# First-layer norms moved to ScalarE, late weights used three steps later, transfers in another order

**Profile.** One profiled execution on the slowest core, in us unless ns is written; L12 is line 12 of the kernel. 1 busy time (PEld: TensorE's weight loads), 2 busy tenths in 40 slices (PEclk: granted clock), 3 DMA queues, 4 the chain that ended last, 5 costly groups with the idle time before them and its releaser, 6 DMA issues.

```text
span 1109.4 us, 21330 instructions
## 1 busy us (share of the span) xinstructions
PE 1047.2 (94%) x7339; PEld 958.0 (86%) x7339; DVE 840.2 (76%) x1696; ACT 675.8 (61%) x1899; POOL 518.8 (47%) x634
## 2 busy tenths in 40 slices
PE   7678999899899799999999999999999999999997
PEld 6568789789778688888899999999999999899997
DVE  6587787887767668887777777778777777777776
ACT  3676666766665445555666666666666666555554
POOL 5474775675685000007844444443444443588200
PEclk9899999999999999999999999999999999999999
DMA  6836756756764286624544564445545543333130
GB/s 210 233 109 203 184 164 204 205 166 205 188 206 149 91 253 179 220 82 157 173 139 140 157 193 152 148 135 159 161 140 177 154 157 99 109 102 93 65 115 19
DMA packets 140778, 171.85 MB, mean 155 GB/s; under 512 B 11264, under 2 KB 103808, under 8 KB 139776
## 3 DMA queue, kind: packets, MB, share of 16 engines
q1 hardware_dynamic: 137312, 161.96, 48.4%
q0 software_dynamic: 3072, 8.39, 2.4%
q10 hardware_dynamic: 288, 0.13, 0.0%
HBM read 122.01 MB, written 48.43 MB: 154 GB/s over the span
## 4 chain that ended last, share of the span: by engine, by line
PE 62%; DVE 15%; POOL 7%; DMA 6%; ACT 5%; issue 3%; SPq 2%; DVEq 0%; POOLq 0%; ACTq 0%
PE ps_m L1712 26%; PE ps_s L1712 9%; PE ps_t L1712 7%; PE ps_b L1712 4%; DMA d_w_head<-parts 3%; POOL d_xs L1341 3%; PE ps_t L1867 2%; PE ps_c L1867 2%; PE ps_c L1712 2%; ACT probs L510 2%; DVE neg_max L800 2%; PE ps_b L858 2%; DMA d_q_scr<-sT 2%; DVE pT L804 1%; PE ps_m L858 1%
## 5 line engine op out<-in xcount | busy, mean ns | idle before, releaser
L1712 PE MATMUL ps_m<-xTa,w_qk 128*128 128x512 f32 x768 | 199.0, 398 | 4.2 <-DVE v L1528 1.6
L1459 ACT ACTIVATE probs_a<-ps_s,neg_max_a 128x256 f32<-128x256 f32 x256 | 117.8, 472 | 139.6 <-DVE neg_max_a L1676 139.6
L1712 PEld LDWEIGHTS ps_m<-xTa,w_qk 128*128 128x128 f32 x768 | 136.8, 188 | 34.7 <-issue 5.4
L510 ACT ACTIVATE probs<-ps_s,neg_max 128x128 f32<-128x128 f32 (+1 forms) x256 | 104.7, 420 | 59.4 <-DVE neg_max L800 58.1
L1676 DVE TENSOR_REDUCE neg_max_a<-ps_s 128x2 f32<-128x512 f32 x128 | 87.8, 690 | 43.3 <-PE ps_s L1712 41.7
L1358 POOL CAST we_down<-raw_down_e 128x256 fp32r<-128x256 f32 x47 | 18.7, 397 | 207.8 <-DMA raw_down_e<-in_we_down 207.8
L1712 PE MATMUL ps_m<-w_v,xTa 128*128 128x256 f32 x768 | 106.1, 288 | 0.0
L1712 PE MATMUL ps_s<-kTa,qTa 128*128 128x256 f32 x768 | 102.9, 283 | 0.3 <-DVE kTa L1498 0.2
L1712 PE MATMUL ps_t<-pTa,v 128*128 128x256 f32 x762 | 102.8, 284 | 0.0
L1712 PEld LDWEIGHTS ps_s<-kTa,qTa 128*128 128x128 f32 x768 | 96.7, 192 | 1.0 <-DVE kTa L1498 0.7
L1712 PEld LDWEIGHTS ps_t<-pTa,v 128*128 128x128 f32 x762 | 96.2, 191 | 0.1
(11 more groups left out here) (261 smaller groups left out, 2793.9 us busy)
## 6 DMA issues: line engine op xcount, KB each, us to landing
w_qk<-d_w_head SPq DMA_DIRECT2D x64, 512.0 KB, 3.9
raw_up<-in_we_up SPq DMA_DIRECT2D x47, 352.0 KB, 3.6
d_w_head<-parts SPq DMA_DIRECT2D x128, 128.0 KB, 2.8
raw_down_e<-in_we_down SPq DMA_DIRECT2D x47, 256.0 KB, 2.9
codes<-in_w_codes SPq DMA_DIRECT2D x64, 128.0 KB
q<-d_q_scr SPq DMA_DIRECT2D x28, 256.0 KB, 5.6
scales<-in_w_scales SPq DMA_DIRECT2D x48, 128.0 KB
d_xs<-zeros SPq DMA_DIRECT2D x16, 384.0 KB, 6.0
```

The costliest lines, as they stand in the source:

```text
L510: last = act.activation(probs[:, g % 3, a * w:(a + 1) * w], ps_s[g % 2][:, a * w:(a + 1) * w], ACT.Exp, bias=neg_max[:, g % 2, a:a + 1], s ...
L1459: last = act.activation(probs[:, s, t, :], ps_s[s][:, t * SEQ:(t + 1) * SEQ], ACT.Exp, bias=neg_max[:, s, t:t + 1], scale=1.0, accum_out=s ...
L1712: last = pe.matmul(out, lhs[i], rhs[j], start=start and n == 0, stop=stop and n == 2, skip_group_check=True)
```

**Starting point.**

- median of 3 runs: 1109.38 us
- profiled execution: time, span: 1111.17 us, 1109.4 us
- PE busy, whole span: 1047.2 us (94%)
- DVE, ACT, POOL busy: 840.2 (76%), 675.8 (61%), 518.8 us (47%)
- 20 to 30 us: PE, DVE, ACT, POOL busy of 10.00: 4.48, 5.26, 1.38, 7.34 us; DMA share 0.83
- 30 to 40 us: the same, and granted clock: 7.22, 3.86, 5.93, 2.13 us; DMA 1.02; PEclk 0.66
- 225 to 250 us: the same, of 25.00: 24.13, 22.42, 16.45, 17.90 us; DMA 0.51

**Reference program.**

```python
# x: (8, 256, 256) float32
xn = layernorm(x)                                    # (x - mean) / sqrt(var + 1e-5), over the last axis
x = x + attention0(xn) + ffn0(xn)                    # first layer
xn = layernorm(x)
x = x + attention1(xn) + experts1(xn)                # second layer: 16 heads of 128, top 2 of 16 experts + shared

def attention0(x):                                   # 16 heads of 16, one k and one v for all heads, causal
    q, k, v = split(x @ Wqkv.T + b)
    return softmax(mask(q @ k.T / 4)) @ v @ out_w.T + out_b

def ffn0(x):                                         # hidden 704, integer weights
    W = lambda wq, s: (wq - 128) * s[:, None]
    return (silu(x @ W(gate).T) * (x @ W(up).T)) @ W(down).T
```

**Modification.** The scale and shift of a norm, (x - mean) * rstd, become x * rstd + shift in every norm but those of the first turn's input: VectorE computes shift = -mean * rstd (one column per tile), ScalarE applies it with a scale and a bias per row. The late weights (down, out, shared experts, router) are taken up from step 8 in place of 5. SyncE issues the store of the scaled q scales, ahead of the gate weights; stores both parts of q of the first sequence ahead of the second's; moves the first chunk behind the first sequence's q load, the second chunk into the late weights, the second sequence's q load to step 0 and the next input load to step 3.

```diff
@@ -133,6 +133,7 @@
     mv = sb("mv", [P, 2 * TP, 2])
     var_eps = sb("var_eps", [P, 2 * TP])
     rstd = sb("rstd", [P, 2 * TP])
+    shifts = sb("shifts", [P, 2 * TP])
     minus_half = sb("minus_half", [P, 2 * TP])
     vf = sb("vf", [P, 2, 2, HD0])
     neg_max = sb("neg_max", [P, 2, 4])
@@ -260,7 +261,7 @@
     late_parts = [(raw_o[:], [w[:] for w in w_o]), (raw_s2[:], [w[:] for w in w_s2]),
                   (raw_gw[:], [w_gate1[:, :, i * EXPERTS:(i + 1) * EXPERTS] for i in range(2)]),
                   *[(raw_s13[:, c, :], [w[:, c, :] for w in w_s13]) for c in range(DC)]]
-    OUT_WEIGHTS, LATE_AT, LATE_LOADS = 1, 5, 6
+    OUT_WEIGHTS, LATE_AT, LATE_LOADS = 1, 8, 6
 
     own = sem("dve_own")
     x_half, x_got = sem("x_half"), sem("x_got")
@@ -275,6 +276,7 @@
     q3_rest = sem("q3_rest")
     cleared = sem("cleared")
     rstd_ok = sem("rstd_ok")
+    shift_ok = sem("shift_ok")
     ln_done = sem("ln_done")
     item_full = Signal(sem("item_full"))
     item_act = Signal(sem("item_act"))
@@ -336,13 +338,16 @@
         def load_x(p):
             sp.dma_start(x_in[:, p % 2, :, :], dram["x"].rearrange("(u t p) n -> u p t n", t=TP, p=P)[p]).then_inc(x_got, 16)
 
+        def store_rows(s, c):
+            sp.dma_start(dram["q_scr"][s, c].rearrange("i p t -> p i t"),
+                         q_both[:, :, c, s * SEQ:(s + 1) * SEQ].bitcast(F32)).then_inc(q_out[s], 16)
+
         def store_q(p, c):
             sp.wait_ge(item_done.sem, item_done.at(0, number["q", p, c] + 1))
             if p:
                 sp.wait_ge(q3_got[1], 64 * p)
             for s in range(2):
-                sp.dma_start(dram["q_scr"][s, c].rearrange("i p t -> p i t"),
-                             q_both[:, :, c, s * SEQ:(s + 1) * SEQ].bitcast(F32)).then_inc(q_out[s], 16)
+                store_rows(s, c)
 
         def load_q(p, s):
             sp.wait_ge(q_out[s], 16 * DC * (p + 1))
@@ -377,6 +382,9 @@
                 .then_inc(landed, 16)
         for dst, name, landed in ((raw_qkv, "w_qkv", qkv_in), (small, "small", qkv_in), (raw_gate, "w_gate", gate_up_in),
                                   (raw_up, "w_up", gate_up_in)):
+            if name == "w_gate":
+                sp.wait_ge(scaled, 1)
+                sp.dma_start(every_scale(dram["q_scales"]), q_scales[:]).then_inc(scales_out, 16)
             sp.dma_start(dst[:], dram[name]).then_inc(landed, 16)
         sp.dma_start(ob[:], dram["out_b"].partition_broadcast(P)).then_inc(ob_in, 16)
         sp.wait_ge(scales_out, 16)
@@ -384,17 +392,18 @@
             load_chunk(n)
         for i in range(2):
             sp.sem_inc(w_out[i].sem, 32)
-        for c in range(DC):
-            store_q(0, c)
+        for s in range(2):
+            for c in range(DC):
+                sp.wait_ge(item_done.sem, item_done.at(0, number["q", 0, c] + 1))
+                store_rows(s, c)
+        load_q(0, 0)
         chunk(0)
-        load_q(0, 0)
-        load_q(0, 1)
-        chunk(1)
         late_loads = [(raw_down, "w_down"), (raw_o, "w_o"), (raw_s2, "w_s2"), (raw_gw, "w_gw"), (raw_s13, "w_s13")]
         for dst, name in late_loads:
             sp.dma_start(dst[:], dram[name]).then_inc(late_in, 16)
+            if name == "w_o":
+                chunk(1)
         sp.dma_start(s_down[:], dram["s_down"].rearrange("(a n) -> a n", a=1).partition_broadcast(P)).then_inc(late_in, 16)
-        load_x(1)
         sp.wait_ge(zero_ok, 1)
         for g in range(ALL):
             p, n = divmod(g, NU)
@@ -404,10 +413,11 @@
                 load_q(p + 1, 0)
             if chunk_of(p, n) is not None and p * CHUNKS + chunk_of(p, n) >= 2:
                 chunk(p * CHUNKS + chunk_of(p, n))
-            if n == 2 and p:
+            if n == (2 if p else 0):
                 load_q(p, 1)
-            if n == 5 and 0 < p < TURNS - 1:
-                sp.wait_ge(x1_ok.sem, x1_ok.at(0, TP * p))
+            if n == (5 if p else 3) and p < TURNS - 1:
+                if p:
+                    sp.wait_ge(x1_ok.sem, x1_ok.at(0, TP * p))
                 load_x(p + 1)
             if n == 8 and p:
                 store_normed(p - 1)
@@ -422,6 +432,12 @@
         for i in range(2):
             sp.wait_ge(w_out[i].sem, w_out[i].at(TURNS * CHUNKS // 2, 0))
         return store_normed, store_logits, store_sum
+
+    def every_scale(t):
+        return t.rearrange("a b (c n) -> (a b c) n", n=P)
+
+    def tiles_of(t):
+        return [t[:, i, :] for i in range(TP)]
 
     def gpsimd(pool):
         pool.memset(zeros[:], 0.0).then_inc(zero_ok, 1)
@@ -563,12 +579,9 @@
             if kind == "ffn":
                 ffn_parts(item)
 
-        every_scale = lambda t: t.rearrange("a b (c n) -> (a b c) n", n=P)
         act.dma_start(q_scales[:], every_scale(dram["w_scales"][0])).then_inc(scales_in, 16)
         act.wait_ge(scales_in, 16)
         act.activation(q_scales[:], q_scales[:], ACT.Copy, scale=HD1 ** -0.5).then_inc(scaled, 1)
-        act.wait_ge(scaled, 1)
-        act.dma_start(every_scale(dram["q_scales"]), q_scales[:]).then_inc(scales_out, 16)
         act.wait_ge(qkv_in, 32)
         for raw, (high, _), scale in qkv_parts:
             act.activation(high, raw, ACT.Copy, scale=scale).then_inc(qkv_high, 1)
@@ -580,11 +593,28 @@
                 act.wait_ge(small_ok, 3)
                 act.wait_ge(pads_zero, 2)
             early_item(item)
+        shifted = [0]
+
+        def normalise(at, xs, outs, done):
+            shifted[0] += 1
+            act.wait_ge(shift_ok, shifted[0])
+            for t, (x, out) in enumerate(zip(xs, outs)):
+                act.activation(out, x, ACT.Identity, bias=shifts[:, at + t:at + t + 1], scale=rstd[:, at + t:at + t + 1]).then_inc(done, 1)
+
         def step(g):
             if 2 <= g < ALL + 2:
                 high_probs(g - 2)
             if g < ALL:
                 exps(g)
+            if g in xn1_at:
+                p, i = xn1_at[g]
+                if i == 0:
+                    act.wait_ge(xn1_out.sem, xn1_out.at(p, 0))
+                normalise(stats_of(i), [x1[p % 2][:, i, :]], [xn1[:, i, :]], norm1_ok.sem)
+            if g in ln_at:
+                p, half = ln_at[g]
+                own_half = slice(half * TP // 2, (half + 1) * TP // 2)
+                normalise(half * TP // 2, tiles_of(x_in[:, p % 2])[own_half], tiles_of(xn)[own_half], ln_done)
             if g in ctx_high_at:
                 p, i = ctx_high_at[g]
                 act.wait_ge(item_done.sem, item_done.at(0, number["ctx", p, i] + 1))
@@ -655,14 +685,17 @@
 
         roots = [0]
 
+        def shift(at, n):
+            roots[0] += 1
+            dve.wait_ge(rstd_ok, roots[0])
+            dve.scalar_tensor_tensor(out=shifts[:, at:at + n], in0=mv[:, at:at + n, 0], scalar=-1.0, in1=rstd[:, at:at + n],
+                                     op0=ALU.mult, op1=ALU.mult).then_inc(shift_ok, 1)
+
         def normalise(at, xs, outs, done):
             roots[0] += 1
             dve.wait_ge(rstd_ok, roots[0])
             for t, (x, out) in enumerate(zip(xs, outs)):
                 dve.tensor_scalar(out, x, mv[:, at + t, 0:1], rstd[:, at + t:at + t + 1], ALU.subtract, ALU.mult).then_inc(done, 1)
-
-        def tiles_of(t):
-            return [t[:, i, :] for i in range(TP)]
 
         def low_of(item, dst, src, high, bias=None):
             dve.wait_ge(item_act.sem, item_act.at(0, act_number[item] + 1))
@@ -811,14 +844,9 @@
                 dve.wait_ge(p_ok.sem, p_ok.at(0, p * NU + group_end[i] + 1))
                 dve.reciprocal(rinv[:], sums[:, i, :]).then_inc(rinv_ok.sem, 1)
             if g in xn1_at:
-                p, i = xn1_at[g]
-                if i == 0:
-                    dve.wait_ge(xn1_out.sem, xn1_out.at(p, 0))
-                normalise(stats_of(i), [x1[p % 2][:, i, :]], [xn1[:, i, :]], norm1_ok.sem)
+                shift(stats_of(xn1_at[g][1]), 1)
             if g in ln_at:
-                p, half = ln_at[g]
-                own_half = slice(half * TP // 2, (half + 1) * TP // 2)
-                normalise(half * TP // 2, tiles_of(x_in[:, p % 2])[own_half], tiles_of(xn)[own_half], ln_done)
+                shift(ln_at[g][1] * TP // 2, TP // 2)
             for item in early[g]:
                 early_item(item)
             for at in back_at.get(g, ()):
```

**After the run.** The edit cost 0.91% of the run time.

The changed kernel took 1118.6 us (median of 4 runs, 1117.8 to 1120.98) against 1109.49 us: ratio 1.0091, 95% interval 1.0076 to 1.0107. The forecast was 1103 us. In the profiled executions the span went from 1109.4 to 1116.1 us. These two lie closer together than the medians, as the traced execution of the kernel before was one of its longer ones (1111.17 us) and that of the changed kernel the shortest of four (1117.8 us).

What follows compares the result with a forecast made beforehand. The prediction took the first layer as bound by transfers starving TensorE at its start and by norms on the chain later. 4.5 - 0.5 + 2.5 = 6.5 us, 1109.4 to about 1103 us, 8 times in 10 between 1098 and 1108.

Steps and rivals of the forecast that it cites:

- The norms: 2.5 of 3.9 us on the chain counted as kept: First layer's later turns: norms stand on the chain with 1.97 us twice; moving them off VectorE keeps 2.5 of 3.9 us.
- ScalarE has idle time for the activations: First layer's later turns: ScalarE can take one 128x256 activation per tile, near 0.43 us, in its idle time.
- The price of one norm, 0.43 us: On ScalarE, each normed tile was to cost one 128x256 activation, near 0.43 us.
- The transfers: 4.5 us less 0.5: Start of first layer: 4.5 of TensorE's 6.19 us idling for the query load come back, less 0.5 for held gate weights.
- the gate weights' wait for the scales: Start of first layer: holding the gate weights until the scales are ready costs little, put at 0.5 us.
- the second layer shifts whole: Second layer: it was to move earlier as a whole, the change acting only in the first layer.
- The way to the other side: Late weights land after step 8 and ScalarE's activations delay its exponentials: near 1112 us; slower by over 0.2% given 0.07.
- the 12.72 us on the chain: Start of first layer: late weights hold the chain 12.72 us; wanted three steps later, they should not eat the gain.

**Why the prediction was wrong.**

The main cause of the slowdown is the move of the norms to ScalarE. With that move alone the kernel took 1117.6 us against 1110.11 (ratio 1.0067). With the new order of the transfers and the later step of the late weights alone it took 1110.24 (ratio 0.9998). The whole change has 1.0091; whether the two together cost more than the norms alone is open, as the intervals overlap. Of the 28 tiles whose norm moved, the 16 of the first layer's output alone brought 1.0040. In the traces the loss stands where a norm on ScalarE holds up what follows it there, and in stretches of slower granted clock behind the longer waits.

- *The norms: 2.5 of 3.9 us on the chain counted as kept.* This is the step that failed: moving the norms did not give 2.5 us back, it cost 7.5 us by the medians. The chain of waits named a pair of VectorE's norms twice with 1.97 us, and the prediction took that as time to be had. Where one turn of the first layer passes to the next, the next turn's input is normed in two such pairs, in the attention units 14 and 15 of the turn's 24. The chain named the second pair, and with the whole change, at a granted clock of 1.00, unit 15 of the second turn did get shorter, from one row maximum of VectorE to the next 3.31 us for 4.43. But the first pair was not on the chain: it ran on VectorE in 1.56 us beside ScalarE's exponentials, the two engines were nearly level there, and what VectorE needed next was ScalarE's tanh. Put on ScalarE, the pair stood ahead of that tanh. The way from the first exponential to TensorE's shared product grew from 3.47 to 4.80 us with the norms moved alone, TensorE's wait from 0.80 to 2.10 us, and unit 14 took 5.72 us for 4.37. Units 14 to 18 together lost 0.92 us with the whole change, and 2.43 us with the norms alone, where the granted clock fell to 0.72 over six microseconds behind that wait. With the pairs placed behind the tanh they lost 0.11 us at a clock of 1.00, though the whole kernel still took 1115.38 us (ratio 1.0051).
- *"ScalarE has idle time for the activations."* It had, but not where it was needed. With only the norms of the first layer's output moved the kernel took 1113.95 us against 1109.02 (ratio 1.004). In the second turn such a norm stood ahead of a copy that VectorE reads next, and VectorE idled 1.06 us there in place of 0.32; each of the last three turns lost 0.5 us at this unit and 0.3 us at another. ScalarE takes its instructions in order: a wait for a late shift holds what stands behind it. For the last of these norms, in the second layer, ScalarE stood idle for 1.47 us, and its copy of the attention probabilities behind it came at 384.48 us and not at 382.52. The Trainium skill, "PSUM — Partial Sum Buffer", section "Engine vs sequencer instructions", says that the queues of ScalarE, VectorE and GpSimd are strict FIFO; these two rows agree.
- *The price of one norm, 0.43 us.* It came from a plain copy of the same shape. With a scale and a bias per row the activation took 0.60 us (median of 28), so 28 of them are 16.8 us, not 12 (the engine's busy time rose by 14.0; two norms in a row overlap and took 1.10 us). The Trainium skill, "ScalarE: Activation LUTs", section "What ACT_TABLE_LOAD costs", gives 186 ns plus 0.833 ns per element, and about 93 ns more for each operand that is a column: an estimate by it is 399 ns for the copy and 585 ns for the norm, close to the 430 and 600 ns of the traces.
- *The transfers: 4.5 us less 0.5.* The sum came out at the place it was read, partly by luck: the first score came 4.26 us earlier, but out of 5.63 us less idling and a last early product that began 1.36 us later. No run shows how much of the 1.36 us is the gate weights' wait for the scales, put at 0.5. At attention unit 11 of the first turn the changed kernel was 7.71 us ahead. That this would reach the end ("the second layer shifts whole") was wrong. GpSimd waited 10.66 us for the landing of a store of prepared weights (a chunk), its tile of the feed-forward's hidden layer was ready at 70.37 us as before (70.64), and TensorE waited 4.07 us for it; at unit 15 the lead was a lag of 1.05 us. With four buffers for the chunk's parts in the changed kernel (1113.87 us), so that GpSimd did not wait for that store, the lead at unit 15 was 4.71 us.
- *The way to the other side.* It named the late weights landing after step 8 and ScalarE's exponentials being delayed, at 1112 us. The late weights held nothing: no wait for them shows among the longer waits of the changed kernel. Nor had they held much before: the 12.72 us on the chain are the time of a transfer, and the waits for its landing were 0.8 us on ScalarE and 0.3 us on VectorE. A delay in ScalarE's order was the cause, of its tanh and copies more than of its exponentials.

Part of the loss is given back in the last turn: with the norms alone the lag goes from 7.65 us at its unit 14 to 4.16 at unit 16. The kernel before stalls there, and its granted clock is 0.72 over 332 to 338 us:

```profile
327.30 0.74 POOL L451 TENSOR_TENSOR parts<-codes,scales 128x256 fp32r<-128x256 f32 x1 [3.29 <-DMA d_w_head<-parts]
...
331.69 0.69 ACT L550 ACTIVATE gated<-ps_m,half_gate 128x512 f32<-128x512 f32 x1 [2.31 <-POOL hT L463]
...
333.76 3.91 PE L858 MATMUL ps_b<-w_s,sT 128*128 128x256 f32 x18 [2.72 <-DVE sT L697]
```

GpSimd waits for a chunk's store, ScalarE's tanh for GpSimd's hidden tile, and TensorE for what follows. With four buffers and nothing else changed, the kernel before took 1106.75 us against 1110.11; no wait for a chunk's store shows in its trace, and it gains 3.43 us over these same two units.

**What to carry to other kernels.**

A line on the chain of waits says that an engine was last there, not by how much: before work is moved off it, look at what the other engine does in the same microsecond and what stands behind the new place in its order. Totals (here VectorE 76% and ScalarE 61% busy) do not tell whether the receiving engine has time at that step. And a gain at the start reaches the end only if every in-order engine on the way, here GpSimd with its wait for stores, gets earlier with it.

**What was not expected of the hardware.**

A long wait on TensorE and a slow clock do not always go together. In the changed kernel's stretches (busy us and instructions of PE, PEld, DVE, ACT and POOL, then granted clock, DMA share, GB/s):

```profile
64.00:70.00 6.00, 2.04 (x9) 1.68 (x8) 2.10 (x5) 3.78 (x15) 5.76 (x8) 0.53 0.50 142
70.00:76.00 6.00, 5.37 (x29) 5.35 (x30) 1.14 (x3) 0.26 (x1) 4.67 (x7) 0.61 0.33 99
76.00:82.00 6.00, 4.20 (x30) 3.18 (x28) 3.78 (x10) 5.25 (x19) 2.63 (x4) 1.00 0.40 115
```

For most of twelve microseconds the clock granted was near the lower of its two levels (1.2 of 2.4 GHz). The wait of 4.07 us for the hidden tile lies in them, but the fall came ahead of it: the clock was 1.00 over 62 to 64 us and 0.60 over 64 to 66, behind two shorter waits of 1.22 and 1.71 us. With four buffers for the chunk's parts and no wait for the tile it fell at the same place (0.59 over 64 to 66 us), but was back at 1.00 over 68 to 70. And one and the same wait of 2.10 us in the second turn was followed by 0.72 over 164 to 170 us with the norms moved alone, and by 1.00 with the whole change. What the clock costs is thus read from the rows behind a wait, not from its length: the 18 matmuls begun at 70.63 us took 4.16 us, and 2.32 us at a clock of 1.00 in the kernel before. There the fall stood at the start (0.62 over 28 to 36 us, where the changed kernel has 1.00): the change moved the stall and the slow clock with it.
